# WKV attention and routed-LoRA FFN on one core: another VectorE order within a batch, and another order of the first loads

## What was changed

At the start all of W is loaded first, then A, gate_w and B. B comes in one transfer, whose rows run over 8 neighbouring outputs (512 bytes in place of 64), into a new tile b_rows; POOL copies it in the order b_stage had, and the split of B writes its columns in the matching order. In the loop, VectorE's order within a quarter changes: `low_hw` moves behind the scan of p, `low_x` of the coming tile moves ahead of the transposes in quarter 3, and the evacuation of out_ps[0] moves from the start of the next quarter to between the two transposes. The instructions themselves stay.

```diff
+        b_rows = sb("b_rows", [P, NE, CH * R])
...
             for n, stage in enumerate(w_stages):
                 sp.dma_start(stage, W_v[:, row:row + stage.shape[1]]).then_inc(w_loaded[n], 16)
                 row += stage.shape[1]
-                if n == 0:
-                    sp.dma_start(a_stage, A.rearrange("e r h -> (e r) h")).then_inc(S["lora_loaded"], 16)
-                    sp.dma_start(gate_stage[0:NE], gate_w).then_inc(S["lora_loaded"], 16)
-                    for e in range(NE):
-                        sp.dma_start(b_stage[:, :, e, :], B[e].rearrange("(t p) r -> p t r", p=P)).then_inc(S["lora_loaded"], 16)
+            sp.dma_start(a_stage, A.rearrange("e r h -> (e r) h")).then_inc(S["lora_loaded"], 16)
+            sp.dma_start(gate_stage[0:NE], gate_w).then_inc(S["lora_loaded"], 16)
+            sp.dma_start(b_rows[:, :, :],
+                         B.rearrange("e (p t) r -> p e (t r)", t=CH)).then_inc(S["lora_loaded"], 16)
...
             nc.gpsimd.partition_all_reduce(largest_all[:, :], largest[:, :], P, MAX).then_inc(S["max_ready"], 1)
 
+            pool.wait_ge(S["lora_loaded"], 16 * 3)
+            nc.gpsimd.tensor_copy(b_stage[:, :, :, :].rearrange("p t e r -> p e t r"),
+                                  b_rows[:, :, :].rearrange("p e (t r) -> p e t r", t=CH)).then_inc(S["b_sorted"], 1)
...
             for n, stage in enumerate(w_stages):
                 dve.wait_ge(w_loaded[n], 16)
                 largest_of(n, stage)
-                if n == 0:
-                    dve.wait_ge(S["lora_loaded"], 16 * (2 + NE))
-                    largest_of(3, a_stage)
-                    largest_of(4, gate_stage[0:NE])
-                    largest_of(5, b_stage[:, :, :, :])
+            dve.wait_ge(S["lora_loaded"], 16 * 3)
+            largest_of(3, a_stage)
+            largest_of(4, gate_stage[0:NE])
+            largest_of(5, b_rows[:, :, :])
...
                     if q == 0 and s.ago(3).real:
-                        evacuate(s.ago(3), 1, 0)
                         evacuate(s.ago(3), 1, 1)
                     if q == 2 and ffn.real:
-                        evacuate(ffn, 0, 0)
                         evacuate(ffn, 0, 1)
...
-                    if o == 1 and ffn.real:
-                        low_hw(ffn, j)
                     if s.real:
                         wait(dve, S["ekv_ready"], n)
                         sums(p_ps, ekv, q, S["p_ready"])
+                    if o == 1 and ffn.real:
+                        low_hw(ffn, j)
...
                     coming = (s, q + 1) if q < PAIRS - 1 else (s.ago(-1), 0)
-                    if coming[0].real and q != 1:
-                        turn_in(*coming)
+                    if q == 1 and s.ago(1).real:
+                        residual(s.ago(1), 0, 0)
+                        residual(s.ago(1), 0, 1)
+                    if q == 3 and s.ago(1).real:
+                        low_x(s.ago(1), 0, 0)
+                        low_x(s.ago(1), 0, 1)
+                    if coming[0].real:
+                        turn_keys(*coming)
+                    if o == 1 and ffn.real:
+                        evacuate(ffn, j, 0)
+                    if coming[0].real:
+                        turn_values(*coming)
                     if q == 0 and ffn.real:
                         low_x(ffn, 1, 0)
                         low_x(ffn, 1, 1)
-                    if q in (1, 2) and s.ago(1).real:
-                        residual(s.ago(1), q - 1, 0)
-                        residual(s.ago(1), q - 1, 1)
-                    if coming[0].real and q == 1:
-                        turn_in(*coming)
-                    if q == 3 and s.ago(1).real:
-                        low_x(s.ago(1), 0, 0)
-                        low_x(s.ago(1), 0, 1)
+                    if q == 2 and s.ago(1).real:
+                        residual(s.ago(1), 1, 0)
+                        residual(s.ago(1), 1, 1)
```

More of the change, by code:

```diff
@@ L209, in wkv_ffn @@
         names = """small_loaded lora_loaded stored0 stored1
-            ident_ready time_ready eps_ready time_float experts wu_turned wu_ready w_parts grow_ready
+            ident_ready time_ready eps_ready time_float experts b_sorted wu_turned wu_ready w_parts grow_ready
             tables decay_ready maxed max_ready
@@ L252, in set_parts @@
             for o in range(2):
-                group([b_stage[:, t].rearrange("p e r -> p (e r)") for t in range(HC * o, HC * o + HC)], sc[:, 1:2],
-                      b_hi[:, half(o)], b_lo[:, half(o)])
+                chunks = slice(HC * o, HC * o + HC)
+                group([b_stage[:, t].rearrange("p e r -> p (e r)") for t in range(CH)[chunks]], sc[:, 1:2],
+                      b_hi[:, :].rearrange("k (p t) -> k t p", t=CH)[:, chunks],
+                      b_lo[:, :].rearrange("k (p t) -> k t p", t=CH)[:, chunks])
             return groups
@@ L514, in turn_weights @@
                     if n == W_GROUPS:
-                        pe.wait_ge(S["lora_loaded"], 16 * (2 + NE))
+                        pe.wait_ge(S["b_sorted"], 1)
+                        pe.wait_ge(S["lora_loaded"], 16 * 3)
                     if n >= len(set_banks):
@@ L688, in turn, with turn_keys @@
                                     ).then_inc(done, 1)
-            def turn_in(b, q):
+            def turn_keys(b, q):
                 if q == 0:
@@ L695, in turn_in, with turn_values @@
                 turn(e_t, e_quad, b, q, S["e_turned"])
+            def turn_values(b, q):
                 if q == 0:
```

## The computation

```python
# x, ctx: [64, 256, 1024] float32, 64 sequences ("batches") of 256 steps
def wkv(w, u, k, v):                      # a recurrence along the 256 steps, for each channel
    def step(carry, kv_t):
        p, q, o = carry                   # o is a running maximum for stability
        no = max(o, u + kt)
        y  = (exp(o - no) * p + exp(u + kt - no) * vt) / (exp(o - no) * q + exp(u + kt - no))
        no2 = max(w + o, kt)
        p, q = (exp(w + o - no2) * s + exp(kt - no2) * n for s, n in ((p, vt), (q, 1)))
    return scan(step, ...)

x = x + wkv(w, u, layernorm(x), ctx)
h = layernorm(x)
logits = h @ gate_w.T                     # 8 experts, the two largest are kept and their weights normalised
wmat = 16 * softmax weights of those two, 0 elsewhere
lora = sum over e of ((h @ A[e].T) * wmat[:, e]) @ B[e].T        # rank 16 each
x = x + h @ W.T + lora                    # W is 1024 x 1024
```

## Baseline

| | before |
|---|---|
| time, median of three runs | 2160.23 us (2159.28 to 2161.72) |
| the profiled execution: its own time, and its span in the trace | 2161.58 us, 2159.8 us |
| TensorE (PE) busy | 1957.1 us, 91% |
| VectorE (DVE) busy | 2023.5 us, 94% |
| ScalarE (ACT) busy | 1636.9 us, 76% |
| GpSimd (POOL) busy | 1008.2 us, 47% |
| chain that ended last, by engine | DVE 49%, PE 22%, issue 15%, ACT 8%, the rest 6% |

### Its profile

How to read it: one execution, slowest core, us unless ns; L and a number is a source line. 1 busy time by engine, 2 the same in 40 slices (tenths; PEclk the granted TensorE clock), 3 DMA queues, 4 the chain that set the end, 5 groups by cost and what they waited for, 6 DMA issues and landing times.

```text
span 2159.8 us, 42820 instructions
## 1 busy us (share of the span) xinstructions
PE 1957.1 (91%) x12250; PEld 1130.0 (52%) x12250; DVE 2023.5 (94%) x4664; ACT 1636.9 (76%) x3481; POOL 1008.2 (47%) x1032
## 2 busy tenths in 40 slices
PE   1399999999999999999999999999999999999999
PEld 1255555555555555555555555555555555555555
DVE  5889999999999999999999999999999999999993
ACT  3677787877877877787787788787787787778762
POOL 1444544454444544544544454445444454454440
PEclk9599999999999999999999999999999999999999
DMA  8334445445445445445445444544544544544511
GB/s 195 99 97 140 115 137 145 119 129 149 112 133 150 117 127 147 121 126 144 132 118 141 136 118 137 145 119 130 147 114 132 150 117 127 146 124 124 143 59 40
DMA packets 198217, 275.31 MB, mean 127 GB/s; under 512 B 33048, under 2 KB 164120, under 8 KB 198048
## 3 DMA queue, kind: packets, MB, share of 16 engines
q1 hardware_dynamic: 198048, 273.82, 46.5%
HBM read 139.50 MB, written 67.11 MB: 96 GB/s over the span
## 4 chain that ended last, share of the span: by engine, by line
DVE 49%; PE 22%; issue 15%; ACT 8%; SPq 3%; DMA 1%; DVEq 1%; ACTq 0%; POOL 0%; POOLq 0%
DVE p_ps L707 10%; DVE q_ps L707 7%; DVE xb L732 6%; DVE e_t L686 5%; DVE v_t L686 5%; DVE den L717 5%; PE out_ps L570 5%; PE out_ps L571 5%; PE out_ps L572 5%; ACT e_nat L419 3%; DVE x_parts L738 3%; PE yx_ps L546 3%; DVE num L717 3%; DVE xb L724 2%; PE hl_ps L554 2%
## 5 line engine op out<-in xcount | busy, mean ns | idle before, releaser
L570 PE MATMUL out_ps<-w_hi,x_parts 128*128 128x512 f16 x2048 | 777.3, 380 | 38.7 <-DVE xb L724 38.7
L571 PE MATMUL out_ps<-w_lo,x_parts 128*128 128x512 f16 x2048 | 776.6, 379 | 0.0
L572 PE MATMUL out_ps<-w_hi,x_parts 128*128 128x512 f16 x2048 | 776.4, 379 | 0.0
L352 POOL TENSOR_TENSOR ek<-e_t,grow 128x512 f32<-128x512 f32 x256 | 325.4, 1271 | 750.5 <-DVE e_t L686 750.5
L364 POOL TENSOR_TENSOR y_t<-num,den 128x510 f32<-128x510 f32 x256 | 324.7, 1268 | 292.6 <-ACT den L448 292.4
L357 POOL TENSOR_TENSOR ekv<-ek,v_t 128x512 f32<-128x512 f32 x256 | 326.5, 1275 | 22.2 <-POOL ek L352 3.3
L707 DVE TENSOR_TENSOR_SCAN q_ps<-own_ps,ek 128x255 f32<-128x255 f32 x512 | 324.4, 679 | 4.8 <-PE hl_ps L556 2.5
L572 PEld LDWEIGHTS out_ps<-w_hi,x_parts 128*128 128x128 f16 x2048 | 200.5, 98 | 242.0 <-issue 0.6
L707 DVE TENSOR_TENSOR_SCAN p_ps<-own_ps,ekv 128x255 f32<-128x255 f32 x512 | 322.8, 676 | 0.0
L570 PEld LDWEIGHTS out_ps<-w_hi,x_parts 128*128 128x128 f16 x2048 | 200.3, 98 | 211.2 <-DVE xb L724 49.5
L465 ACT ACTIVATE x_parts<-yx_ps 128x512 f16<-128x512 f32 x256 | 152.6, 596 | 203.4 <-PE yx_ps L546 203.4
(11 more groups left out here) (118 smaller groups left out, 3257.8 us busy)
## 6 DMA issues: line engine op xcount, KB each, us to landing
xb<-in_x_dram SPq DMA_DIRECT2D x128, 512.0 KB, 5.0
ctx_sb<-in_ctx_dram SPq DMA_DIRECT2D x256, 256.0 KB, 5.5
e_quad<-e_nat SPq DMA_DIRECT2D x1024, 64.0 KB, 2.0
out_dram<-xb SPq DMA_DIRECT2D x128, 512.0 KB, 2.9
xb<-in_L_ffn_W_dram SPq DMA_DIRECT2D x1, 2048.0 KB, 9.6
xn<-in_L_ffn_W_dram SPq DMA_DIRECT2D x1, 1024.0 KB, 5.9
x_parts<-in_L_ffn_W_dram SPq DMA_DIRECT2D x1, 1024.0 KB, 9.7
y_t<-in_L_ffn_A_dram SPq DMA_DIRECT2D x1, 512.0 KB
```

What stands on the lines that cost most here:

```text
L352: nc.gpsimd.tensor_tensor(ek[:, i], e_t[:, i], grow[:, 2 * q:2 * q + 2, :], ALU.mult).then_inc(S["ek_ready"], 1)
L570: nc.tensor.matmul(out_ps[o][:, :], x_hi[:, j, k, :], w_hi[:, k, at], start=(k == 0), stop=False)
L571: nc.tensor.matmul(out_ps[o][:, :], x_hi[:, j, k, :], w_lo[:, k, at], start=False, stop=False)
L572: nc.tensor.matmul(out_ps[o][:, :], x_lo[:, j, k, :], w_hi[:, k, at], start=False, stop=False)
```

## On the chip

The changed kernel takes 2087.32 us (2086.43 to 2091.38, four runs); the kernel before, run beside it, 2159.76 us. The profiled spans are 2159.8 and 2086.2 us.

A forecast was written before the change was run, and what follows sets the result against it. VectorE was taken to set the loop's pace, busy all but about 0.75 us of a 32 us batch. 2160 less 45 (its wait) less 10 (the start) gave 2105 us, 8 in 10 between 2088 and 2127.

The forecast's parts named there:

- VectorE's wait for the high part of hw would go: In the loop, VectorE's wait for hw_hi in quarter 1 goes: 0.72 to 0.75 us for some 62 batches, 45 us.
- two causes, low_x sooner and low_hw later: In the loop, low_x starts TensorE some 1.2 us sooner; low_hw behind the p scans covers the 0.88 us gap with 1.27 us.
- the work of VectorE stays the same: In the loop, VectorE's work is unchanged and it runs through without the wait, at about 31.3 us a batch.
- the earlier evacuation serves to cover the product on POOL: In quarter 3, two evacuations and the value transpose, about 2 us, cover POOL's 1.27 us product despite the later key transpose.
- the start brings 10 us: At the start, one transfer of B lets the exponentials' moves be issued from about 14 us, 9 us earlier: 10 us gained.
- The way to slower: In the loop, hw_lo 1.2 us later makes LoRA products wait twice a batch, TensorE's work becomes 32.7: 2187 us; slower 0.03.

## Looking back

### Why the prediction was too small

The main cause of the 72.4 us is VectorE's order in the loop: a batch takes 30.94 us in place of 32.05, 1.11 us less in each of about 62. Two things make it up. Idle time of VectorE fell by 0.74 us a batch, from 1.01 to 0.27; its work took 0.37 us less, 30.68 in place of 31.05 us, with the same instructions. Taken one after the other, the three changes of order add up: with low_x moved alone the kernel takes 2118.1 us, 41.6 less than before; with low_hw moved as well (and the new order of the first loads) 2100.0 us, 18.1 less; with the evacuation moved as well 2087.3 us, 12.6 less.

- **That VectorE's wait for the high part of hw would go**, 0.72 to 0.75 us a batch, 45 us in all, is what happened: 0.74 x 62 is 46 us of idle time. That the sizes agree is in part luck. The forecast took 0.75 us for all of VectorE's idle time; it was 1.01 us, as the list of waits leaves out gaps of under 0.15 us. And it gave two causes, low_x sooner and low_hw later, and did not say which was needed. Moved alone, low_x takes VectorE's idle time to 0.44 us, with no wait for the high part of hw left; the last 0.17 us came from the earlier evacuation. Moved alone, low_hw takes the kernel only to 2132.6 us, with 0.85 us of idle time left: in that kernel low_x still stands behind a key transpose that then waits 25.2 us in 1600 for the moves of the exponentials. So low_x's place is what took most of the wait away. A second ring ran through it, over TensorE, ScalarE's norm and the moves, which the forecast did not see and which needed the same move.
- **That the work of VectorE stays the same** is the step that failed. low_hw, put between the p scans and the num that needs their result, runs in time that VectorE had spent on waiting for its own last result: num started 1.300 us after the scans did, hw_lo starts 1.177 us after them. Most of this wait lies within the scans' own recorded span of 1.27 us and counts as busy; what is left, 0.035 us, is too short for the list of waits. Putting low_hw back alone gives 2105.8 us, 18.4 us more, with no wait for the high part of hw: that is what its place is worth once low_x is early. In size: 0.37 us x 62 is 23 us that the sum did not have. Moved alone, low_hw takes 0.32 us of work off a batch; put back alone, it adds 0.21 us of work and 0.04 us of idle time. How the rest divides was not taken apart.
- The section "Optimizing Scalar/DVE Operations" of the Trainium skill's "Perfetto Trace Analysis" says that the half of an instruction's latency in which its write is acknowledged overlaps with the next instruction. The trace agrees for a next instruction that is independent (it starts 1.177 us after the scans, before their span of 1.27 us has ended) and shows what one that needs the result pays (0.12 us more).
- **That the earlier evacuation serves to cover the product on POOL**: the list has no wait of VectorE for that product, and has none with the evacuations put back either, so it was not needed for that. What the forecast did not price is the other side of it. With the evacuations put back to the start of the next quarter the kernel takes 2100.0 us, 12.6 us more, nearly all of it idle time of VectorE ahead of them (0.44 us a batch in place of 0.27).
- **That the start brings 10 us** failed too: the runs show no gain there. B's eight transfers are gone from the queue, but the moves of the exponentials were issued at 18.88 us and not at 14, because four transfers of ctx now held the queue for 11.69 us; the first key transpose came 6.6 us sooner than in the profiled execution before, and 3.9 to 4.0 us sooner than in two other kernels with the old order of loads (those with low_x or low_hw moved alone). Then 5.0 us went back: the long rows bring B in another order, and the split writes every eighth column. ScalarE's halves took 2.54 and 2.76 us in place of 0.69, VectorE's 2.49 and 2.50 in place of 0.75, and VectorE waited 3.0 us for the first. After B is split the lead is 1.65 us on the profiled execution before, and those two other kernels are 0.9 and 1.1 us ahead of the changed one. That the 5.0 us are the cost of the column order is read from the traces; no kernel was run with B's columns in plain order.
- The Trainium skill's "SBUF — State Buffer", in the section "Door 1: The DMA port swizzle", says that accesses run at full bandwidth while consecutive ones hit the same 16-byte line. Every eighth float16 column is 16 bytes on; the trace agrees, with 2.5 us in place of 0.7 for the same 128x512 elements.
- **The way to slower**, TensorE waiting for a later low part of hw, did not come: that wait is 1.4 us in 1600.

Summed by the traces: 46 us of idle time, 23 us of work, 1.65 us at the start and some 2 us while the loop fills give about the 73.4 us by which the last key transpose is earlier in the one profiled execution than in the other. The 1.65 us among them are within the spread of the start from one execution to another. The forecast had 45 for the idle time, nothing for the work and 10 for the start.

One thing was nearly a trap. With low_x put back behind the transposes, and the evacuation left at its new place, the kernel takes 2260.8 us. With low_x at its old place and the evacuation at its old place too (low_hw moved alone) it takes 2132.6 us, so it is the two together that cost some 128 us: the evacuation needs TensorE's last products, behind it stands low_x, and TensorE's next product waits for low_x. With half of the moves of the exponentials left out as well it still takes 2235.0 us, so the moves are not what binds it; there TensorE stands still for 2.0 us a batch, and its granted clock falls to a half behind that.

### What to carry to other kernels

When an in-order engine sets the pace, look at the distance between the starts of a producer and its consumer as well as at its waits: an independent instruction put between them may cost little (here 0.07 us in place of 0.20), and the busy share doesn't show it. Before a wait is to be removed, follow every ring that runs through the instruction to be moved; taking one apart shows the next, and an instruction that waits for another engine should not stand ahead of the one which that engine needs next. A layout that makes a transfer short is paid for where the data is put in order again; here the reordered writes took 5.0 us, and of the shorter transfer no gain was left that the runs show.

### What the runs showed of the hardware

- A VectorE instruction right behind a pair of 128x255 scans starts 1.16 to 1.18 us after the pair's start if it does not need their result (a subtraction, a CAST and a MAX8), and 1.30 us after it if it does (num and den).
- Writing 128x512 float16 at every eighth column took 2.54 and 2.76 us on ScalarE (0.69 in a row) and 2.5 us on VectorE (0.75 in a row).
- In the kernel with low_x behind the transposes again and half of the moves left out, TensorE stood still for 2.0 us at the end of a batch up to 1006.6 us, and its granted clock then fell from 1.00 to 0.50 (1.2 GHz), as in the 2.5 us from 1008.6 to 1011.1 us. Its work took 1.0 us a batch longer than in the changed kernel, where the clock was 1.00 over 300 to 1900 us.
